# Relative-position bands of a decoder block: written in strips of 16 rows instead of 32

**Profile.** The page is one execution under the profiler, slowest core; times in us unless marked ns, Lnnn a source line. Parts: engine busy times, 40 slices in busy tenths (PEclk is TensorE's granted clock), DMA queues, the critical chain, the costliest instruction groups (busy, mean ns, idle before and its releaser), DMA issues.

```text
span 1089.9 us, 12036 instructions; the slowest of 8 cores (1068.2 to 1089.9 us)
## 1 busy us (share of the span) xinstructions
PE 782.6 (72%) x4478; PEld 418.1 (38%) x4478; DVE 316.8 (29%) x847; ACT 248.8 (23%) x536; POOL 155.5 (14%) x137
## 2 busy tenths in 40 slices
PE   4988898996686799998884655465446545645887
PEld 1676676775446455446431111111111111111334
DVE  2534464564446357524210000000000000000015
ACT  1545555565222545314000000000000000000103
POOL 0035464563443010000000000000000000000101
PEclk9998898898796989999996687668767766777798
DMA  9599999999939911248999999999999999999981
GB/s 269 159 285 317 301 279 292 325 278 319 314 93 324 313 33 47 93 161 290 301 332 348 348 348 345 352 348 345 348 352 349 345 345 346 352 342 346 338 290 44
DMA packets 55449, 309.50 MB, mean 284 GB/s; under 512 B 6928, under 2 KB 7312, under 8 KB 46432
## 3 DMA queue, kind: packets, MB, share of 16 engines
q1 hardware_dynamic: 54528, 305.59, 84.9%
q10 hardware_dynamic: 864, 3.15, 0.9%
HBM read 267.82 MB, written 40.89 MB: 283 GB/s over the span
## 4 chain that ended last, share of the span: by engine, by line
PE 23%; another core or an unknown queue 16%; DMA 7%; SPq 2%; DVE 2%; issue 0%; ACT 0%; ACTq 0%; DVEq 0%
PE d_ps_u L1660 14%; PE d_ps_p L1690 6%; DMA next_wg<-in_e_Wg 4%; DMA keep<-in_e_W 3%; SPq L1625 2%; PE d_ps_y L1698 1%; DVE ctx L1831 1%; DVE ctx L1812 1%; PE d_ps_t L1670 1%; PE d_ps_q L1751 0%; PE d_ps_q L1676 0%; PE d_ps_u L1738 0%; PE d_ps_t L1745 0%; PE d_ps_u L1762 0%
## 5 line engine op out<-in xcount | busy, mean ns | idle before, releaser
L622 POOL TENSOR_SCALAR a_sc<-a_sc,a_inv 128x512 f32<-128x512 f32 x64 | 101.7, 1590 | 110.1 <-DVE a_inv L545 104.1
L1812 DVE COPY ctx<-d_ps_u 128x512 f32<-128x512 f32 x16 | 11.1, 691 | 337.0 <-PE d_ps_u L1660 337.0
L1990 POOL TENSOR_TENSOR tok<-tok,first_wg 128x512 f32<-128x512 f32 x4 | 4.9, 1265 | 629.6 <-DMA first_wg<-in_c_bo 629.6
L1927 ACT ACTIVATE ctx<-d_ps_u 128x512 f32<-128x512 f32 x16 | 9.6, 597 | 303.8 <-PE d_ps_u L1660 303.8
L1690 PE MATMUL d_ps_p<-first_w,ctx 128*32 128x512 f32 x256 | 43.4, 840 | 35.3 <-DMA first_w<-in_e_W 33.6
L1660 PE MATMUL d_ps_u<-next_wg,first_hT 128*32 128x512 f32 x256 | 41.7, 811 | 37.5 <-DMA next_wg<-in_e_Wg 37.5
L1660 PE MATMUL d_ps_u<-first_wg,first_hT 128*32 128x512 f32 x256 | 41.7, 810 | 35.6 <-DMA first_wg<-in_e_Wg 35.6
L1690 PE MATMUL d_ps_p<-keep,ctx 128*32 128x512 f32 x256 | 41.2, 792 | 33.9 <-DMA keep<-in_e_W 32.2
L430 ACT ACTIVATE a_stage_q<-rows_sums 128x640 f32<-128x640 f32 x64 | 45.0, 704 | 87.6 <-PE rows_sums L293 83.3
L1660 PE MATMUL d_ps_u<-first_w,first_hT 128*32 128x512 f32 x256 | 43.5, 842 | 29.9 <-DMA first_w<-in_e_W 28.8
L1660 PE MATMUL d_ps_u<-next_w,first_hT 128*32 128x512 f32 x256 | 42.5, 824 | 29.5 <-DMA next_w<-in_e_W 28.7
(11 more groups left out here) (246 smaller groups left out, 1311.9 us busy)
## 6 DMA issues: line engine op xcount, KB each, us to landing
first_w<-in_e_W SPq DMA_DIRECT2D x15, 4096.0 KB, 66.1
first_wg<-in_e_Wg SPq DMA_DIRECT2D x8, 4096.0 KB, 66.6
next_w<-in_e_W SPq DMA_DIRECT2D x7, 4096.0 KB, 66.4
next_wg<-in_e_Wg SPq DMA_DIRECT2D x7, 4096.0 KB, 65.9
keep<-in_e_W SPq DMA_DIRECT2D x6, 4096.0 KB, 66.7
band_q<-a_stage_q SPq DMA_DIRECT2D x64, 272.0 KB, 10.2
band_k<-a_stage_k SPq DMA_DIRECT2D x64, 272.0 KB, 11.7
a_rk<-band_k SPq DMA_DIRECT2D x16, 1072.0 KB, 14.5
```

The costliest lines, as they stand in the source:

```text
L622: pool.tensor_scalar(sc[i % SC][:, :], sc[i % SC][:, :], inv[:, i:i + 1], None, ALU.mult).then_inc(sem["a_normed"], 1)
L1812: dve.tensor_copy(pre[:, 1, :], ps_u[:, 1, :]).then_inc(sem["d_pre_g"], 1)
```

**Timings so far.**

| What | Before |
|---|---|
| median of three runs | 1097.94 us |
| the profiled execution's own time | 1091.71 us |
| its span on the slowest core (core 0) | 1089.9 us, granted clock 0.838 |
| spans of the 8 cores | 1068.2 to 1089.9 us |
| TensorE busy (matmuls) | 782.6 us, 72% |
| VectorE, ScalarE, GpSimd busy | 316.8, 248.8, 155.5 us |
| DMA moved | 309.50 MB, mean 284 GB/s |
| idle of TensorE ahead of the scores, waiting for `a_rk` | 30.7 us |
| idle of ScalarE ahead of the copies to `a_stage_k`, waiting for a band write | 11.3 us |

**Reference program.**

```python
# x: (8, 512, 512) fp32; H = 16 heads, D = 32, S = 512
def attention(x):                       # self-attention with relative positions
    q, k, v = heads(x @ Wq + bq), heads(x @ Wk + bk), heads(x @ Wv + bv)
    scores = einsum('bhqd,bhkd->bhqk', q, k)
    pos_emb = dist_emb[pos_l - pos_r + 511]         # (l, r) -> row of a (1023, 32) table
    rel_q = einsum('bhld,lrd->bhlr', q, pos_emb)
    rel_k = einsum('bhrd,lrd->bhlr', k, pos_emb)
    probs = softmax((scores + rel_q + rel_k) / sqrt(D))
    return layernorm(einsum('bhqk,bhkd->bhqd', probs, v) @ Wo + bo + x)
x = layernorm(x + attention(x))
x = layernorm(x + cross_attention(x, ctx_1024))     # 16 heads, causal
x = layernorm(x + slot_experts(x))                  # 16 experts, 512 -> 2048 -> 512, gated
```

**Patch.** One constant is changed. It sets the number of strips, and with it the rows of a strip, the columns that each row writes, the pitch of the scratch tensor, and what the semaphores of the writes count to.

```diff
-GROUPS = 4
+GROUPS = 8
```

**Outcome.** Change in run time: +1.8%.

| What | Before | After |
|---|---|---|
| median | 1108.33 us (4 runs) | 1114.97 us (4 runs) |
| ratio after / before | | 1.0175, 95% interval 1.013 to 1.022 |
| the profiled execution's own time | 1091.71 us | 1117.52 us |
| spans of the 8 cores | 1068.2 to 1089.9 us | 1097.9 to 1115.7 us |
| first load of the norm stage on SyncE, by core | 303.6 to 321.2 us, mean 310.9 | 327.4 to 338.1 us, mean 333.0 |

What follows compares the result with a forecast made beforehand. The prediction took the DMA engines to bound the self-attention stage. It added 100 us for slower 16-row writes and took off 5 us for fewer bytes, giving 1,190 us, with a range of 1,100 to 1,265.

Steps and rivals of the forecast that it cites:

- A narrow partition range holds writes down to 170 to 200 GB/s; with 16 rows the rate halves, and two thirds of 150 us are lost.: Self-attention band writes: 32 partitions per write hold the rate down, 16 rows would be slower again; +100 us.
- SyncE is held up by full queues, not by its own work.: Self-attention, SyncE issuing 16 writes per head: an issue lands 10 us later, so the rate of a write decides.
- DMA bounds the stage, so DMA time saved or added moves the end.: Self-attention, 60 to 290 us: DMA busy share 1.00 at 302 GB/s; the expert stage starts after it.
- 5 to 6 us less by bytes.: Self-attention band transfers: 3% off the writes, about 2% off the reads, some 1.7 MB, saves 5 to 6 us at 302 GB/s.

**Why the prediction missed.**

The forecast was 1,190 us, 8% more; measured was 1.75% more, with a median of 1,115 us. That the kernel got slower at all was right by luck: the reason given for it was not the one at work, and the size was wrong with it.

**The cause.** The change doubles the band writes, and SyncE now has 20 transfers per head to hand over instead of 12. That fills its time. Between 60 and 300 us it waited for others 30 to 40 us before the change, by core, and at most 1.0 us after it. Handing over took 155 to 176 of 230 us before and 209 to 211 after. The DMA engines' mean share fell from 1.005 to 0.948, and a head, measured from one k read to the next, takes 16.7 us instead of 15.0. With the kernel before and eight transfers of 1 KB added per head, a head took 16.8 us: the count of transfers is enough for the whole loss of pace, without fewer rows or other bytes in any write. With the 32-row writes each cut in two and the columns left alone, the kernel lost 1.76%, the change's whole loss.

**"A narrow partition range holds writes down to 170 to 200 GB/s; with 16 rows the rate halves, and two thirds of 150 us are lost."** This is the term of +100 us, and the step that failed first. It rested on a misreading: the slices of 170 to 200 GB/s from 228 to 230.7 us were taken for the k writes handed over from 215.7 us. Those had landed by 226.1 us, 5.6 to 7.1 us after their hand-over. The slices held reads, 4.9 KB to a packet where a write's packet has 2176 B. Where almost only writes, or only writes, were served they moved at 360 GB/s from 218 to 221 us, and at 184 in the 2 us after. The sum itself gave a warning: 2.23 MB at 170 to 200 GB/s are 11 to 13 us, which with 6.5 us for the rest is more than the 15 us of a head.

What the runs showed in its place is no halving. Stretches in which only writes move had a mean of 305 GB/s before and 252 after, and after the change 353 where nine or more transfers were outstanding, that is, handed over and not yet landed. With the 32 rows taken from all over the partitions the mean was 290 GB/s and the head stayed at 15.0 us, so at 32 rows no effect of the partition range is shown. With the 16 rows of the changed kernel spread in the same way, a head took 16.15 us instead of 16.7. That is 0.6 us, about 8 us over 14 heads, where the forecast had 100.

The Trainium skill, page "SBUF — State Buffer", section "Door 1: The DMA port swizzle", gives 189 GB/s for partitions 0 to 31 and 104 for 0 to 15. This case's traces don't agree for writes that follow one another on a queue: 360 GB/s with strips of 32 rows from 218 to 221 us, and 217 GB/s with strips of 16 rows from 158 to 162 us after. There the measurement decides. Strips that follow one another lie in different partitions, and that they overlap would explain it, but no run isolates this.

**"SyncE is held up by full queues, not by its own work."** This step put the cost that came true at nothing. It was read from a landing time of 10 us, which was true of 12 transfers per head, and SyncE then waited for others only about 2 to 2.5 us of each head's 15. It was not asked how much SyncE could take on. The rows had the answer: even with transfers of 272 KB, four k writes held SyncE for 4.2 us and four q writes for 2.8 us. At 0.5 us, about the median of a q write before the change, eight more need 4 us, more than was idle.

**"DMA bounds the stage, so DMA time saved or added moves the end."** After the change this is false: the DMA share fell to 0.948 and the stage got longer. Before the change it is open. With the rows of the 32-row writes spread, the DMA share stayed at 1.02 and a head at 15.0 us, while SyncE waited 62.5 to 68.0 us for staged bands, by core. TensorE, before the change, was busy for 196.2 of the 230 us from 60 to 290 us and waited 30.7 us for k reads between 60 and 300 us. What set the pace then was not isolated.

**"5 to 6 us less by bytes."** Right in its direction: with eight writes per head kept, the columns cut and the reads taken without shear, the kernel took 0.9915 (0.986 to 0.997) of its time before, 3 to 16 us less.

**What stays open.** SyncE's round of 20 transfers takes 16.7 us. After the change a hand-over took 0.63 us on the mean when at most eight transfers were outstanding, 0.96 us with nine or ten, and 1.28 us with eleven or more. So about 20 times 0.63, 12.6 us, would be needed even with a short queue. This is an estimate from these means. What makes the other hand-overs longer, the room in the queue or the making of the transfers' descriptions, wasn't separated. Putting the k writes on ScalarE's queue was to tell, but it held ScalarE for 8 us per head and made the kernel 8% slower. It is also open why the kernel with the transfers of 1 KB lost 0.8% by its ratio and the change 1.75% at the same pace. Part of it is how far runs of the kernel before differ: against the six shortest of the 15 on its chip, the kernel with 1 KB transfers is 1.6% slower. And 5 us lie behind the stage: from the start of the norm stage to the end it took 768 us on the mean of the cores, and the changed kernel 773.

**What to carry to other kernels.**

Count the transfers that one queue has to hand over per round, give each the time that the trace shows for a quick one (about 0.5 us here, even for 1 KB), and compare what is added with what the issuing engine has idle. Cutting a transfer in two to save 3% of its bytes pays only while that engine is well ahead, which its waits for its producers show. A saturated DMA share says nothing of this: once the issuing engine is the slower one, the DMA share falls, the landing times get shorter, and the kernel gets slower.

Before a rate is read off a stretch of DMA, find out whose bytes move there, from the landing times and the size of the packets. Here reads were taken for writes, and the largest term of the forecast came from it.

**What the runs showed of the hardware that I had not expected.**

- Handing over a transfer held SyncE for 0.44 us at 1 KB and 0.45 us at 272 KB in the same quick stretch, and for 1.91 us at 1 KB elsewhere in the round. It took longer the more transfers were outstanding: 0.63 us with at most eight, 1.28 us with eleven or more.
- With the k writes handed over by ScalarE and the q writes by SyncE, the two at the same time took about 1.08 us and 0.97 us per write, against 0.64 us in a quick stretch on a single queue. The Trainium skill, page "DMA: Bandwidth & Descriptors", section "Issuing engines are not separate DMA queues", says that issuing from several engines saves only the sequencer's own time, "which is usually small relative to the DMA itself". No saving was seen in this run, which cost ScalarE 8 us per head. The quoted half doesn't hold in this kernel, where that time set the pace: a write of 132 KB took SyncE 0.64 us, and at 217 GB/s its data need 0.6 us.
- Writes of 32 neighbouring rows, several on one queue, moved at 360 GB/s for 3 us and at 184 GB/s in the 2 us after. Taking the rows from all over the partitions, with bytes and transfers unchanged, didn't raise the mean of the stretches with nothing but writes (290 GB/s, for 305).
